# The first attention's last sample, the weights' maxima and the turning order at group stages in an eight-stage kernel

## The diff under test

The drain step 8 of the first attention is no longer run: its parts (weigh, turn heads, turn out, project out, and their VectorE and ScalarE sides) are handed to the second attention, whose step 0 runs them for sample 7. The ternary stage's tick in the second attention is then 8 + b and not 9 + b. The maxima over the partitions are made by a turn on TensorE, a reduction on VectorE and a product with ones on TensorE, in steps 6 and 7. For the group stages the first group's turning moves from step -1 into the attention's drain, between the last sample's turn and its output projection; on VectorE the second half's normalisation is split into statistics in step 7 and application in the drain, and step -1 of the group stage comes behind the drain. In an attention step both turns of the probabilities now stand ahead of the turn of the output.

```diff
             then = next_stage(st)
-            if then in GROUPED and b >= NB - 2:
-                group_norm(dve, then, 0, 0, b - (NB - 2))
+            if then in GROUPED and b == NB - 2:
+                group_norm(dve, then, 0, 0, 0)
+            if then in GROUPED and b == NB - 1:
+                group_stats(dve, then, 0, 1)
             if (then in GROUPED or st == 4) and b + 2 >= NB:
...
-            return min(k + 2, NB) if k < NB else k + 1
+            return min(k + 2, NB) if k < NB else k + 2
...
                    .then_inc(S["amax_ready"], 1)
-            if st == 0 and b == 7:
-                for i in range(2):
-                    dve.wait_ge(S["set_red"], i + 1)
-                    scale, inv = amax[:, 4 + i:5 + i], amax[:, 6 + i:7 + i]
-                    dve_then(dve, dve.tensor_scalar(scale, amax[:, 2 + i:3 + i], 1.0 / QB, None, ALU.mult))
-                    dve.reciprocal(inv, scale).then_inc(S["scale_ready"], 1)
+            if (st, b) == (0, MAXIMA_AT):
+
+                dve.wait_ge(S["set_red"], 1)
+                dve.tensor_reduce(amax[0:2, 2:3], ps[0:2, 6, 0:P], AX.X, ALU.max).then_inc(S["amax_ready"], 1)
+                dve.wait_ge(S["amax_ready"], 3)
+                dve.tensor_scalar(am_any[0:2, :], ident[0:2, 0:2], amax[0:2, 2:3], None, ALU.mult).then_inc(S["amax_ready"], 1)
+            if (st, b) == (0, MAXIMA_AT + 1):
+                dve.wait_ge(S["set_red"], 2)
+                dve_then(dve, dve.tensor_scalar(amax[:, 4:6], ps[:, 6, 0:2], 1.0 / QB, None, ALU.mult))
+                dve.reciprocal(amax[:, 6:8], amax[:, 4:6]).then_inc(S["scale_ready"], 2)
             if st == 2 and 0 <= b < 3:
...
-        VALUE_BIAS_AT = NB + 2
+        MAXIMA_AT, VALUE_BIAS_AT = 6, NB + 2
+
+        def maxima(pe, k):
+
+            if k == MAXIMA_AT:
+                pe.wait_ge(S["v_ready"], projected_by(k))
+                pe.wait_ge(S["tern_added"], shown(k - 2))
+                pe.wait_ge(S["lora_kept"], LORA_PAIRS)
+                pe.wait_ge(S["amax_ready"], 2)
+                pe.transpose(ps[0:2, 6, 0:P], amax[:, 0:2], ident[:, :]).then_inc(S["set_red"], 1)
+            if k == MAXIMA_AT + 1:
+                pe.wait_ge(S["v_ready"], projected_by(k))
+                pe.wait_ge(S["tern_added"], shown(k - 2))
+                pe.wait_ge(S["amax_ready"], 4)
+                pe.matmul(ps[:, 6, 0:2], ones[0:2, :], am_any[0:2, :], start=True, stop=True).then_inc(S["set_red"], 1)
...
                 if a < 2:
-                    k = m - 1 if a == 0 else NB + m
+                    k = NB * a + m - 1
                     if a == 0 and m == 0:
                     wait(pe, S["lora_kept"], shown(k - 2, LORA_PAIRS))
+                    if a == 1:
+                        pe.wait_ge(S["set_dve"], 4 + 1)
                     if k > VALUE_BIAS_AT:
...
                     transpose_in(b + 1, o)
-                if exists(b - 1):
-                    weigh(b - 1, o)
+                if ends:
+                    ends[0](m, o)
                 if exists(b + 1) and not (b < 0 and a == 0):
                     project_q(b + 1, o)
-                if exists(b - 1):
-                    turn_heads(b - 1)
+                if ends:
+                    ends[1](m)
                 if exists(b + 1) and b >= 0:
                     turn_probs(b, 0)
-                if exists(b - 1):
-                    transpose_out(b - 1, o)
                 if exists(b):
                     turn_probs(b, 1)
-                if exists(b - 1):
-                    project_out(b - 1, o)
+                if ends:
+                    ends[2](m, o)
+                if b == NB and st + 1 in GROUPED:
+                    group_transpose(pe, st + 1, 0, 0)
+                if ends:
+                    ends[3](m, o)
                 if beside:
+                    maxima(pe, k)
                     tern_turn(pe, k)
...
                     five_exp(act, b + 3)
-                if exists(b - 1):
+                if exists(b - 1) or a == 1 and b == 0:
                     act.wait_ge(S["o_done"], N(b))
                     act.copy(headT[:, :], ps[:, 7, :]).then_inc(S["hT_ready"], 1)
+                if b == NB and st + 1 in GROUPED:
+                    group_copy(act, st + 1, 0, 0, S["hid_done" if a == 1 else "lg_done"], 0)
                 if exists(b):
...
                 beside = a == 0 or a == 1 and b >= 0
-                k = b if a == 0 else b + NB + 1
+                ends, m = (own, b - 1) if exists(b - 1) else (earlier if b == 0 else (), NB - 1)
+                k = NB * a + b
                 if a == 0 and b == 1:
...
                     tern_add(dve, k)
-                if exists(b - 1):
-                    normalise(b - 1, o)
+                if ends:
+                    ends[0](m, o)
+                if b == NB and st + 1 in GROUPED:
+                    group_apply(dve, st + 1, 0, 0, 1)
                 if exists(b + 1):
...
                                           bc(key_scale[:, b + 1, :], KT, 1), ALU.mult).then_inc(S["k_ready"], 1)
-                if exists(b - 1):
-                    dve.wait_ge(S["oT_done"], N(b))
-                    wait(dve, S["y_done"], N(b) - 2)
-                    dve.tensor_copy(oT[:, o, :, :], ps[:, 7, 0:D].rearrange("p (k n) -> p k n", k=KT))\
-                       .then_inc(S["oT_ready"], 1)
-                    dve.wait_ge(S["y_done"], N(b))
-                    wait_bias(dve, st, b - 1)
-                    dve.scalar_tensor_tensor(xs(b - 1), ps[:, 4, 0:D], gate(st), xs(b - 1), ALU.mult, ALU.add)\
-                       .then_inc(S["x_added"], 1)
+                if ends:
+                    ends[1](m, o)
                 if a < 3:
                         ln_apply(dve, st, b + 2, s, xn[:, s, :])
-                    if exists(b) and b >= NB - 2:
-                        group_norm(dve, 7, 0, 0, b - (NB - 2))
+                    if b == NB - 2:
+                        group_norm(dve, 7, 0, 0, 0)
+                    if b == NB - 1:
+                        group_stats(dve, 7, 0, 1)
                 if beside:
                 side_work_dve(dve, st, b)
+
+            def add_output(b, s):
+                dve.wait_ge(S["oT_done"], N(b) + 1)
+                wait(dve, S["y_done"], N(b) - 1)
+                dve.tensor_copy(oT[:, s, :, :], ps[:, 7, 0:D].rearrange("p (k n) -> p k n", k=KT)).then_inc(S["oT_ready"], 1)
+                dve.wait_ge(S["y_done"], N(b) + 1)
+                wait_bias(dve, st, b)
+                dve.scalar_tensor_tensor(xs(b), ps[:, 4, 0:D], gate(st), xs(b), ALU.mult, ALU.add).then_inc(S["x_added"], 1)
...
                     tern_tokens(pool, k - 1)
-                if k == 5:
-                    for i in range(2):
-                        pool.wait_ge(S["amax_ready"], i + 1)
-                        pool.partition_all_reduce(amax[:, 2 + i:3 + i], amax[:, i:i + 1], P, RMAX).then_inc(S["set_red"], 1)
...
+            group_stats(dve, st, g, half)
+            group_apply(dve, st, g, s, half)
+
+        def group_stats(dve, st, g, half):
             for i in range(2):
                 ln_stats(dve, st, GROUP * g + 2 * half + i, i)
+
+        def group_apply(dve, st, g, s, half):
             for i in range(2):
...
                     hidden(g, s)
-                if group_exists(g + 1):
+                if g >= 0 and group_exists(g + 1):
                     group_transpose(pe, st, g + 1, 1 - s)
...
                     prepare(eng, next_stage(st))
-                    if st != 3:
+                    if st != 3 and next_stage(st) not in GROUPED:
                         steps[next_stage(st)](-1, 1)
-                steps[st](NG if st in GROUPED else NB, 0)
+                if st != 0:
+
+                    steps[st](NG if st in GROUPED else NB, 0)
+                if st + 1 in GROUPED:
+                    steps[st + 1](-1, 1)
             experts(eng)
...
             shifted = shifted_dve(dve)
-            run("dve", dve, [attention_dve(dve, 0), None, attention_dve(dve, 1),
+            first, ends = attention_dve(dve, 0)
+            run("dve", dve, [first, None, attention_dve(dve, 1, ends)[0],
                              wide_dve(dve, lambda j: j == 2 and shifted(-1, 1)), shifted, None,
-                             attention_dve(dve, 3), choose_dve(dve)], prepare_dve, experts_dve)
+                             attention_dve(dve, 3)[0], choose_dve(dve)], prepare_dve, experts_dve)
...
```

More of the change, by code:

```diff
@@ L48, in flamingo_program @@
     ALU, ACT, AX = mybir.AluOpType, mybir.ActivationFunctionType, mybir.AxisListType
-    RMAX = bass.bass_isa.ReduceOp.max
     NB = A["x"].shape[1]
@@ L566, in tern_product @@
             pe.wait_ge(S["tern_copied"], m + 1)
-            pe.wait_ge(S["v_ready"], k + 1 if k <= NB else k)
+            pe.wait_ge(S["v_ready"], k + 1)
             wait(pe, S["lora_kept"], shown(k - 2, LORA_PAIRS))
@@ L807, in prepare_pe @@
                 weights_in(pe, 7)
-        SET_DVE_ALL = 4 + 2 + 4 + 6 + KT
```

(24 more changed lines are left out.)

## What the kernel has to compute

```python
x = x + tanh(g_xattn[0]) * attention_0(layernorm(x), ctx, mask)     # causal, key mask multiplies the scores
x = x + tanh(g_ffn[0])   * ternary(layernorm(x))                    # clip(round(x / scale), -127, 127) @ (w - 1) + bias
x = x + tanh(g_xattn[1]) * attention_1(layernorm(x), ctx)           # one key and value head for all 16
x = x + tanh(g_ffn[1])   * lora_ffn(layernorm(x))                   # weights fake-quantised:
#   scale = max(abs(w)) / 127;  wq = clip(round(w / scale), -128, 127) * scale
x = x + tanh(g_xattn[2]) * attention_2(layernorm(x), ctx)           # with relative positions
x = x + tanh(g_ffn[2])   * top2_lora(layernorm(x))
x = x + tanh(g_xattn[3]) * attention_3(layernorm(x), ctx, mask)
x = x + tanh(g_ffn[3])   * experts(layernorm(x))                    # 32 experts, each takes its 8 best tokens
```

## Baseline

| | |
|---|---|
| median of 3 runs | 755.35 us (753.28 to 776.24) |
| profiled execution | 755.98 us |
| its span, slowest core (5) | 754.2 us (cores 740.4 to 754.2) |
| PE busy | 626.8 us (83%) |
| DVE busy | 400.9 us (53%) |
| ACT busy | 277.6 us (37%) |
| POOL busy | 245.1 us (32%) |
| HBM read | 79.99 MB |

### One profiled run, no edit

The page is one execution under the profiler, slowest core; times in us unless marked ns, Lnnn a source line. Parts: engine busy times, 40 slices in busy tenths (PEclk is TensorE's granted clock), DMA queues, the critical chain, the costliest instruction groups (busy, mean ns, idle before and its releaser), DMA issues.

```text
span 754.2 us, 16176 instructions; the slowest of 8 cores (740.4 to 754.2 us)
## 1 busy us (share of the span) xinstructions
PE 626.8 (83%) x6506; PEld 452.2 (60%) x6506; DVE 400.9 (53%) x941; ACT 277.6 (37%) x521; POOL 245.1 (32%) x347
## 2 busy tenths in 40 slices
PE   5999996898986999889998979989966995566665
PEld 5777774686864567778776767777844432222223
DVE  2778882587784220667775857877663141111112
ACT  1445542245542312454544434564631321111110
POOL 2165447313943411343334423221022431111111
PEclk9999996599995999999999999999996897865658
DMA  8970000000030000000000008800006899999981
GB/s 228 303 265 3 1 2 0 1 2 1 1 113 1 0 1 0 1 3 2 2 3 1 3 2 262 298 1 3 1 2 226 259 338 350 349 349 341 341 313 63
DMA packets 12074, 83.66 MB, mean 111 GB/s; under 512 B 3392, under 2 KB 4800, under 8 KB 7360
## 3 DMA queue, kind: packets, MB, share of 16 engines
q1 hardware_dynamic: 8128, 80.65, 31.3%
q0 software_dynamic: 2560, 1.06, 0.6%
q10 hardware_dynamic: 1312, 0.92, 0.5%
HBM read 79.99 MB, written 1.05 MB: 107 GB/s over the span
## 4 chain that ended last, share of the span: by engine, by line
PE 49%; DMA 17%; DVE 13%; issue 12%; ACT 4%; POOL 4%; SPq 0%; DVEq 0%; POOLq 0%; ACTq 0%
DMA weights_early<-in_experts 9%; DMA expert_slot<-in_experts 6%; PE ps L1295 4%; PE ps L1815 4%; PE ps L864 4%; PE ps L1826 4%; PE ps L928 3%; PE ps L936 3%; DVE nm L1140 3%; PE ps L977 2%; PE ps L2028 2%; PE ps L2047 2%; PE ps L1241 2%; ACT wide L1440 2%; DVE probs L1145 2%
## 5 line engine op out<-in xcount | busy, mean ns | idle before, releaser
L2129 DVE COPY o_part<-ps 128x256 f32<-128x256 f32 x32 | 13.6, 425 | 116.2 <-PE ps L2047 109.2
L1996 POOL DMA_DIRECT2D o_all<-o_part x64 | 32.1, 506 | 122.2 <-DVE o_part L2129 121.9
L1140 DVE TENSOR_REDUCE nm<-ps 128x8 f32<-128x1024 f32 x48 | 58.6, 1220 | 17.9 <-PE ps L928 17.7
L928 PEld LDWEIGHTS ps<-kT,qm 32*128 32x128 f32 x768 | 48.2, 192 | 21.2 <-issue 21.2
L300 POOL TENSOR_TENSOR veps<-mv,const 128x1 f32<-128x1 f32 x48 | 11.3, 235 | 150.5 <-DVE mv L295 143.4
L1145 DVE TENSOR_TENSOR probs<-ps,nm 128x1024 f32<-128x1024 f32 x48 | 58.8, 1225 | 1.6
L928 PE MATMUL ps<-kT,qm 32*128 32x128 f32 x768 | 57.5, 289 | 0.0
L936 PE MATMUL ps<-const,probs 128*128 128x128 f32 x384 | 52.7, 283 | 3.5 <-ACT probs L1051 3.4
L1051 ACT ACTIVATE probs<-probs 128x1024 f32<-128x1024 f32 x48 | 49.8, 1058 | 14.0 <-DVE probs L1145 13.9
L1102 ACT COPY probs<-ps 128x1024 f32<-128x1024 f32 x48 | 48.0, 1027 | 7.0 <-PE ps L936 6.6
L936 PEld LDWEIGHTS ps<-const,probs 128*128 128x128 f32 x384 | 45.4, 146 | 7.4 <-ACT probs L1051 6.0
(11 more groups left out here) (272 smaller groups left out, 1433.9 us busy)
## 6 DMA issues: line engine op xcount, KB each, us to landing
weights_early<-in_experts SPq DMA_DIRECT2D x12, 2048.0 KB, 26.9
expert_slot<-in_experts SPq DMA_DIRECT2D x8, 2048.0 KB, 42.6
wide<-in_experts SPq DMA_DIRECT2D x3, 2048.0 KB, 32.5
weights_mid<-in_experts SPq DMA_DIRECT2D x3, 2048.0 KB, 35.8
after_slot<-in_experts SPq DMA_DIRECT2D x3, 2048.0 KB, 38.9
groups_slot<-in_experts SPq DMA_DIRECT2D x3, 2048.0 KB, 42.6
weights_early<-in_weights SPq DMA_DIRECT2D x1, 2377.5 KB, 30.0
weights_early<-in_weights SPq DMA_DIRECT2D x1, 2180.0 KB, 18.1
```

The lines of the kernel that those rows point to most:

```text
L928: last = pe.matmul(ps[:, g, j * P:(j + 1) * P], qm[rows, s, j % 2, j // 2, :], kT[rows, s, j // 2 % KEY_TILES[a], :], start=False, stop=Tr ...
L1140: dve.tensor_reduce(most, scores, AX.X, ALU.max).then_inc(S["max_done"], 1)
L1996: eng.dma_start(o_all[CT * t + e:CT * t + e + 1, :, :], o_part[CT * t:CT * t + NB, i:i + 1, :])\
```

## Measured

The edit cost 1.9% of the run time.

| | before | after |
|---|---|---|
| median | 756.59 us (753.28 to 776.24) | 777.7 us (768.67 to 785.29) |
| ratio | | 1.0192, 95% interval 1.0108 to 1.0276 |
| profiled execution, its slowest core's span | 755.98 us, 754.2 us (core 5) | 771.34 us, 769.5 us (core 4) |
| PE busy | 626.8 us | 635.1 us |
| granted clock by core | 0.894 to 0.920 | 0.886 to 0.904 |

The change made the kernel slower by about 1.9%. The medians include executions that some cores spent at a lower clock; the ratio leaves them out and sets 768.67 and 771.34 us against 753.28 to 757.83 us, 14.5 us more.

What follows compares the result with a forecast made beforehand. TensorE was taken as the bound, losing time mainly where the pipeline drains. Savings of 16 + 4 + 3 = 23 us, the turning order adding nothing net, gave 732 us as likeliest, between 722 and 743.

Steps and rivals of the forecast that it cites:

- The turning order ... nothing net.: Attention steps: most of 16.5 us waiting for normalised heads goes, but the output projection waits 0.5 us in 22 steps.
- The outcome that was given 2%: Slower kernel: shifted waits chain TensorE to VectorE in every step and the clock falls there too, about 760 us; 2%.
- The first boundary: Between the first two attentions: 30 us against 45.8, 16 us less if the clock stays up, some 7 if it drops.
- The two drains: Drains into group stages: weighing the last sample first hides waits of 4.38 and 3.37 us, about 4 us each.
- The tail: After the second drain: moves up with the expert loads; the next group's normalisation behind the drain may give 1 us back.

## Afterwards

### Why the prediction was wrong

**The outcome and its causes.** The change was forecast to save 23 us and cost about 14 (ratio 1.0192). The main cause is the turning order: with the old order put back alone, the ratio fell to 0.9896 (0.9785 to 1.0007), 22 us less. The second is one VectorE instruction held by GpSimd. With that meeting taken away alone, by rounding before the value bias is added, the ratio was 1.003 (0.9949 to 1.011), 12 us less. With both it was 0.9764 (0.9613 to 0.9914), about 18 us faster than before the change. The order's cost was the failed step, and the meeting was absent from the sum. How the 32 us divide is less sure than that both count: the meeting cost 12.2 us in the second attention's samples with the new order and 6.2 with the old one, and taking both away gained 4 to 7 us over taking one away in a stage whose program neither of them touches.

**"The turning order ... nothing net."** This is the step that failed. The change put both turns of the probabilities ahead of the turn of the output, which had stood between them. The forecast set the waits for the normalised heads that go away (16.5 us before) against 0.5 us for the projection's copy in each of 22 steps. The first term came about (3.7 us are left) and the second was exact (11.4 us in 22 waits). But the output's turn had also covered the time until the second set of exponentials was ready. With it moved behind, TensorE waits there instead: 11.5 us against 3.1 with the old order. Over these three places the new order waits 26.6 us and the old one 19.3, read on one core with the meeting away in both. Most of the rest of the 20 us between them goes with the clock: up to the last attention's last addition it was at half for 47 us in the median of the cores with the new order and for 10 us with the old. One of the two largest pieces on that core is near the end of the second attention: the clock falls right behind a wait of 1.78 us for the exponentials, stays at half over two more waits (0.75 and 0.52 us) and the drain, 17.1 us in all, and the same eight turns took 1.97 us and not 1.09. With the old order, behind a wait of 1.70 us, it fell for 3.4 us or not at all. The drains into the group stages, which the change had made short, then ran partly at half clock: about 8.5 us each against 6.4 with the old order. In the last attention, where no meeting happens, samples 0 to 6 took 79.2 to 81.3 us with the new order and 77.4 with the old.

**The outcome that was given 2%.** The prediction named one way to be slower: the shifted waits chain TensorE to VectorE in every step and the clock falls there as well, at about 760 us. That is in part what happened. The clock did fall with the shifted waits, but mostly in the last steps of an attention and not in every one, and the waits that grew were for ScalarE's exponentials. With the order as the only cause of loss (the meeting away) the kernel took 758 to 765 us.

**What was not in the sum.** The step in which the ternary stage's tick reaches the value bias moved from the second attention's step 1 to step 2, since the tick there is now 8 + b and not 9 + b. In step 2 its addition stands between the layer norm's statistics, which set GpSimd going, and VectorE's second rounding pass. It takes 1.2 us with its wait, enough for GpSimd's 4.5 us subtraction to start 0.17 us earlier than the pass. The pass then took 5.43 us and not 1.20, TensorE waited 4.06 us, and its clock in the 20 us around this wait's end was 0.59 on that core. Samples 0 to 6 of the second attention took 85.3 us and not 67.9, by both causes together. Moving the value bias alone in the kernel before made the same 5.43 us pass, and those samples took 73.5 us. By the Trainium skill (SBUF — State Buffer, "SBUF: two separate sides") VectorE in a two-port mode and GpSimd share a pair of ports under an exclusive lock, and whichever starts first blocks the other for its whole instruction. The trace agrees: the pass ends 1.07 us after the subtraction that it met, about what it takes alone (1.20). In which mode the pass runs, no run here shows.

**The first boundary** was forecast to give 16 us if the clock held and 7 if it fell. Measured as the forecast measured it, from TensorE's start of the first attention's last sample to the second attention's step 1, it took 28.6 us on five of eight cores and 31.7 to 33.3 on the others, where 30 was forecast; before it was 44.0 in the median. So that term was right, and the 45.8 us it started from were those of the slowest core. Between VectorE's additions, a slightly other stretch, the gain was 11.6 us, and 13.1 with both causes away. The mechanism held too: the tokens' wait of 4.29 us is gone with GpSimd's all-reduce, and the drained sample runs in the next stage's first step. No run took the all-reduce or the drain away alone, so their shares are not shown.

**The two drains** were forecast at 4 us each and gave 4.1 and 5.0, and 6.1 each with both causes away. The waits of 4.38 and 3.37 us ahead of the turning are gone (the second had no releaser in the profile, so that it was for the tokens was a guess). With both causes away the clock was at full through the drain into stage 7 on every core, and at half for at most 3.4 us around the one into stage 3.

**The tail** was forecast to lose 1 us and lost 4.4. SyncE's queue, first before, then after, at the loads that follow the last attention's last addition:

```profile
570.73 0.33 SPq L1989 DMA_DIRECT2D weights_mid<-in_experts  x1
...
586.82 0.33 SPq L1989 DMA_DIRECT2D groups_slot<-in_experts  x1
```

```profile
582.69 0.33 SPq L2028 DMA_DIRECT2D weights_mid<-in_experts  x1
...
602.40 0.33 SPq L2028 DMA_DIRECT2D groups_slot<-in_experts  x1
```

The third load (the second is left out here) waits for the last merge. It came 16.1 us after the first load before, and 19.7 us after it now. Both halves of the second group's normalisation now stand behind the drain, and its turning waits 5.05 us and not 2.30, which is 2.75 of the 3.6 us. I had taken the two loads ahead of it to fill that time; they do not, and the 3.6 us go to the end. This is read from the traces. No run took it away alone, and it stays in the version with both causes away (187.1 us against 183.0).

**What the sum was worth.** Without the two causes the kernel took 740.21 us, inside the forecast range, and 21.2 us were gained over the four stretches that the forecast priced (13.1 + 6.1 + 6.1 - 4.1), where 23 were forecast. That closeness is in part luck: by these cuts the boundary gave 3 us less than its 16 and the tail cost 3 us more than its 1, and the drains gave 4 us more than their 8. What was mispriced was an order of two TensorE groups, and what was missed is a shift of one step.

**What stays open.** In stage 4 every kernel with the changed program has a stop of TensorE ahead of the last products of one group, put down to its own issue; the two with the old program have none, on any core. Here it is in the version with both causes away, core 4:

```profile
427.34 0.22 PE L1375 MATMUL ps<-probs,weights_early 128*32 128x32 f32 x2 [1.10 <-issue]
```

From stage 4's last addition to the last attention's sample 0 the kernels with the changed program took 28.3 to 31.8 us by core, where it was 26.8 with the old one (29.0 on one core). It is one of three parts of the 7.5 us that the change lost in the long middle stretch; the others are the 1.8 to 3.9 us of the turning order in the last attention and the longer samples of stage 4 on five cores. The version with both causes away has the stop too and lost only 0.3 us in that stretch, since the two other parts were gone on most of its cores. What stops TensorE there, and what makes stage 4 longer on some cores, was not tested.

### What to carry to other kernels

Before moving a short operation out from between two others, ask what both of its neighbours wait for. If each is released by another engine, the short one is filler for both, and its own wait was not the cost. Look at the granted clock behind a step before pricing its waits by their sum: here waits of 1.78, 0.75 and 0.52 us in a row came with up to 17.1 us at half clock, waits of 1.70 and 0.83 us with 3.4 us or none, and an order that added 7.3 us of waiting cost nearly three times that. And when a change shifts the step in which side work falls, list the long VectorE and GpSimd instructions of the old and new step, since which of the two starts first decides which is held.

### What the runs showed of the hardware

A VectorE instruction that is held by GpSimd shows no idle time: the wait is in its own duration, 5.43 us for a 128x2048 pass that takes 1.20. It goes the other way too. On core 4 after the change, a GpSimd instruction on 128x1 that began 0.16 us behind a rounding pass of VectorE (143.81, 1.25 us long) took 1.14 us and ended with the pass; away from such passes the same kind takes 0.19 us:

```profile
143.97 1.14 POOL L383 TENSOR_TENSOR t_veps<-t_mv,const 128x1 f32<-128x1 f32 x1 [14.35 <-DVE t_mv L377]
145.19 1.55 POOL L385 TENSOR_TENSOR t_rstd<-t_veps,const 128x1 f32<-128x1 f32 x1
```

The two partition all-reduces of 128x1 that the change removed show 0.72 us of busy time, but GpSimd did its next work 6.65 us later. A 0.17 us difference in who starts first decided about 12 us of the kernel's time with the new turning order, and about 6 us of the second attention with the old one.
